# Moving all of GpSimd's parameter work behind the turning of the second weight

## What was changed

GpSimd's whole chain now waits for the second weight, where only its second part did. ScalarE's sines and the vector engine's reciprocal leave tile (0, 1) for the fifth tile, (1, 0). The token groups are multiplied later: the first at tile (2, 3) instead of (1, 3), the last still at (7, 1); for this, the loop over the batches begins at 2 and ends one batch earlier.

```diff
--- before.py
+++ after.py
@@ -243,17 +243,19 @@
         def group_of(g, j):
 
             if not isinstance(g, int):
-                return g - 1 if j == 3 else None
-            return {(NB - 2, 1): NB - 3, (NB - 2, 3): NB - 2, (NB - 1, 1): NB - 1}.get((g, j))
+                return g - 2 if j == 3 else None
+            return {(NB - 3, 1): NB - 5, (NB - 3, 3): NB - 4, (NB - 2, 1): NB - 3, (NB - 2, 3): NB - 2,
+                    (NB - 1, 1): NB - 1}.get((g, j))
 
         def whole(eng, tile):
 
-            for j in range(TILES):
-                tile(0, j)
-            with eng.Fori(1, NB - 2) as g:
+            for g in range(2):
                 for j in range(TILES):
                     tile(g, j)
-            for g in range(NB - 2, NBT):
+            with eng.Fori(2, NB - 3) as g:
+                for j in range(TILES):
+                    tile(g, j)
+            for g in range(NB - 3, NBT):
                 for j in range(TILES):
                     tile(g, j)
 
@@ -748,11 +750,6 @@
                 if tile00:
                     for r in range(6, KT):
                         ortho_square(r)
-                if tile01:
-
-                    act.wait_ge(base_ready, 1)
-                    act.activation(zr, tmp[0], ACT.Sin)
-                    act.activation(zi, tmp[0], ACT.Sin, scale=0.5).then_inc(sines, 1)
                 if kind == "token":
                     slot_in(0)
                     slot_out(0)
@@ -796,6 +793,11 @@
                     if not ahead:
                         slot_in(3)
                     slot_out(3)
+                if isinstance(g, int) and (g, j) == (1, 0):
+
+                    act.wait_ge(base_ready, 1)
+                    act.activation(zr, tmp[0], ACT.Sin)
+                    act.activation(zi, tmp[0], ACT.Sin, scale=0.5).then_inc(sines, 1)
                 if next_span(g, j) is not None:
                     for e in (-2, -1):
                         keep_chars(next_span(g, j), e)
@@ -1111,6 +1113,10 @@
                 if not first or j >= 2:
                     finish(i - 2, (j + 2) % 4, 1)
                 slot_in(0)
+                if isinstance(g, int) and (g, j) == (1, 0):
+
+                    dve.wait_ge(base_ready, 1)
+                    dve.reciprocal(norm[:, :], norm[:, :]).then_inc(norm_ready, 1)
                 if first and j == 1:
                     weight_scale(1)
                 col = j if text else TILES
@@ -1136,9 +1142,6 @@
                     residual(i, j, 0)
                 if first and j == 1:
                     residual(i, j, 1)
-
-                    dve.wait_ge(base_ready, 1)
-                    dve.reciprocal(norm[:, :], norm[:, :]).then_inc(norm_ready, 1)
                 if isinstance(g, int) and (g, j) == (NB - 1, 2):
 
                     dve.wait_ge(sum_spread, 3)
@@ -1270,6 +1273,7 @@
 
 
             pool.wait_ge(tok_taken, 3)
+            pool.wait_ge(w_lo[1], 2 * KT)
             flat = ein[:, :, :].rearrange("p a b -> p (a b)")
             exp(flat, flat, tmp[0][:, 0:2 * H2], tmp[1][:, 0:2 * H2], tmp[2][:, 0:2 * H2])
             dt_, ea, ai = ein[:, 0, :], ein[:, 1, :], prm[:, 0, :]
@@ -1293,7 +1297,6 @@
             pool.tensor_tensor(norm[:, :], norm[:, :], tmp[1][:, 0:H2], ALU.add).then_inc(base_ready, 1)
 
 
-            pool.wait_ge(w_lo[1], 2 * KT)
             exp(tmp[5], tmp[3], tmp[1], tmp[2], tmp[4])
 
             pool.wait_ge(sines, 1)
```

## The computation

```python
# tokens: a diagonal state-space kernel, x holds C as (channel, head, state, re/im)
dt = exp(log_dt); A = -exp(inv_A_real) + 1j * A_imag        # tiled to 128 heads
dtA = A * dt[:, None]
Cc = B * C * (exp(dtA) - 1.0) / A
K = 2.0 * einsum('chn,hnl->chl', Cc, exp(dtA[:, :, None] * arange(1024))).real   # (8, 128, 1024)
# text: characters are looked up, trigrams formed, and a decaying mean is taken over time
hdc = 0.7 * chars * roll(chars_m1, 1) * roll(chars_m2, 2) + 0.3 * chars
txt = einsum('ts,bsd->btd', M, hdc)                          # (8, 512, 1024)
h = concatenate([K, txt], axis=1)                            # (8, 640, 1024)
h = h + layernorm(h) @ (weight * block_mask).T
h = h + layernorm(h) @ (dequant(base_packed, scales) + w_ortho).T
```

## The kernel as it stood

| what | value |
|---|---|
| median of three runs | 999.97 us |
| the profiled execution | 997.17 us, span 995.5 us, granted clock 0.985 |
| TensorE matmuls busy | 917.0 us (92%) |
| vector engine busy | 728.7 us (73%) |
| ScalarE busy | 478.6 us (48%) |
| GpSimd busy | 381.0 us (38%), 492 instructions |
| GpSimd, first part of the parameters | 19.15 to 65.93 us |
| GpSimd, idle until the second weight is turned | 65.73 us |
| GpSimd, rest of the parameters and group 0 | 131.66 to 237.7 us |
| chain that ended last | TensorE 64%, vector engine 20%, ScalarE 8% |

### Profiler output for the unedited kernel

How to read it: one execution, slowest core, us unless ns; L and a number is a source line. 1 busy time by engine, 2 the same in 40 slices (tenths; PEclk the granted TensorE clock), 3 DMA queues, 4 the chain that set the end, 5 groups by cost and what they waited for, 6 DMA issues and landing times.

```text
span 995.5 us, 14416 instructions
## 1 busy us (share of the span) xinstructions
PE 917.0 (92%) x4434; PEld 453.2 (46%) x4434; DVE 728.7 (73%) x1549; ACT 478.6 (48%) x780; POOL 381.0 (38%) x492
## 2 busy tenths in 40 slices
PE   3284689999999999999999999999999999999997
PEld 2152444444544454454445445454545444444443
DVE  7978989888788778778876887797888445445342
ACT  3685554454444444454444454444544545545431
POOL 3860069995390076019205800859592000000000
PEclk9997699999999999999999999999999999999999
DMA  8841132423224341422243332333222352224412
GB/s 273 271 142 32 23 70 53 80 64 70 69 66 88 83 90 43 88 63 68 63 93 69 81 84 68 70 64 70 64 64 64 66 126 64 64 64 78 112 43 64
DMA packets 184554, 81.47 MB, mean 82 GB/s; under 512 B 171840, under 2 KB 175040, under 8 KB 184512
## 3 DMA queue, kind: packets, MB, share of 16 engines
q1 hardware_dynamic: 184512, 80.94, 34.0%
HBM read 18.00 MB, written 20.97 MB: 39 GB/s over the span
## 4 chain that ended last, share of the span: by engine, by line
PE 64%; DVE 20%; ACT 8%; issue 5%; DMA 1%; SPq 1%; DVEq 0%; ACTq 0%
PE psA L412 10%; PE psA L414 10%; PE psA L413 10%; PE psB L431 10%; PE psB L429 10%; PE psB L430 10%; DVE hrow L1034 3%; ACT z L649 3%; PE psT L449 3%; DVE s_lo L893 2%; DVE s L886 2%; ACT hrow L641 2%; DVE prod L877 1%; PE psG L404 1%; DVE prod L862 1%
## 5 line engine op out<-in xcount | busy, mean ns | idle before, releaser
L412 PE MATMUL psA<-w_hi,s_hi 128*128 128x512 f16 x640 | 243.1, 380 | 3.1 <-DVE w_lo L843 3.1
L413 PE MATMUL psA<-w_lo,s_hi 128*128 128x512 f16 x640 | 243.1, 380 | 0.0
L414 PE MATMUL psA<-w_hi,s_lo 128*128 128x512 f16 x640 | 243.1, 380 | 0.0
L429 PE MATMUL psB<-w_hi,z_hi 128*128 128x512 f16 x624 | 237.3, 380 | 2.0 <-DVE w_lo L843 1.9
L430 PE MATMUL psB<-w_lo,z_hi 128*128 128x512 f16 x624 | 237.5, 381 | 0.0
L431 PE MATMUL psB<-w_hi,z_lo 128*128 128x512 f16 x624 | 237.3, 380 | 0.0
L649 ACT ACTIVATE z<-hrow,row_mean 128x1024 f32<-128x1024 f32 x80 | 92.1, 1151 | 206.1 <-DVE row_mean L1014 109.7
L618 ACT ACTIVATE s_hi<-s 128x256 f16<-128x256 f32 x160 | 66.1, 413 | 120.4 <-DVE s L886 118.9
L1034 DVE SCALAR_TENSOR_TENSOR hrow<-h_rows_lo,rowscale,hrow 128x1024 f32<-128x1024 f16 x40 | 89.6, 2239 | 31.7 <-ACT hrow L641 31.4
L893 DVE TENSOR_TENSOR s_lo<-s,s_hi 128x256 f16<-128x256 f32 x160 | 98.7, 620 | 16.2 <-ACT s_hi L618 16.0
L1363 POOL TENSOR_TENSOR zg<-zp,ones 128x80 f32<-128x80 f32 x16 | 8.4, 525 | 254.9 <-PE psT L449 254.8
(11 more groups left out here) (205 smaller groups left out, 1245.3 us busy)
## 6 DMA issues: line engine op xcount, KB each, us to landing
out<-hrow SPq DMA_DIRECT2D x39, 512.0 KB, 3.0
tok<-in_L_attn_weight SPq DMA_DIRECT2D x8, 512.0 KB, 6.6
tok<-in_L_ffn_w_ortho SPq DMA_DIRECT2D x6, 512.0 KB, 4.2
w_hi<-in_L_ffn_base_packed SPq DMA_DIRECT2D x1, 2048.0 KB, 10.7
s<-in_L_attn_mask SPq DMA_DIRECT2D x3, 512.0 KB, 6.3
z_parts<-in_L_attn_mask SPq DMA_DIRECT2D x3, 512.0 KB, 6.4
idx<-in_x_txt SPq DMA_DIRECT2D x8, 129.0 KB, 3.2
idx<-in_x_txt SPq DMA_DIRECT2D x8, 128.0 KB, 3.5
```

The source lines that it names most:

```text
L412: pe.matmul(psA[:, h, :], hi, wh, start=(k == 0), stop=False)
L413: pe.matmul(psA[:, h, :], hi, wl, start=False, stop=False)
L414: mm = pe.matmul(psA[:, h, :], lo, wh, start=False, stop=(k == KT - 1))
L429: pe.matmul(psB[:, h, :], z_cols[0][:, k, :], wh, start=(k == 0), stop=False)
```

## Measured

Run time stayed within half a per cent, down by 0.44%.

Over 15 runs of each kernel the time went from 999.39 us to 995.1 us (medians; the changed kernel's runs lie between 991.81 and 997.05 us). The ratio is 0.9956, 95% interval [0.9943, 0.9968]: 4.3 us faster, inside the predicted range and a little better than the 997 us that were forecast. The profiled execution took 993.39 us, span 991.7 us, clock 0.986. In the changed kernel a line of the program bears a number that is 2 or 3 higher than before.

A forecast was written before the change was run, and what follows sets the result against it. TensorE was taken to bound the kernel from about 132 us on, the vector engine's chain before. About 4 us removed early, less 1 us net for moved work, gave about 3 us: 997 us, range 990 to 1001.5.

The forecast's parts named there:

- The head start in the weight preparation: Weight-preparation rounds: without GpSimd beside them, the vector engine's masking, scan and coefficient instruction save about 2 us, all on the chain.
- The sines and the table reload: Tile that turns the second weight: removing ScalarE's sines saves a 1.28 us square-root table reload, and the reciprocal 0.5 us.
- The charge for the same work beside the first tiles: GpSimd's 46.8 us now run between 130 and 177 us; wide instructions there last longer, charged at 1 us net.
- the opening stretch: First tiles: the first 27 us of moved GpSimd work are narrow and disturb little, so this stretch may even gain.
- The token groups: Groups need 37 us each with 43 us between them in the crowded part; no TensorE wait for them was seen.
- The feared stall: Fifth tile: vector engine, there from about 178 us, waits some 8 us for GpSimd, passed to TensorE; would bring 1005 us.
- The first group: Exponentials, token parameters and the first token group were to end near 285 us instead of 238.

## Looking back

### Why the prediction was right, and where it was not

- **Main cause.** The changed kernel is 4.3 us faster (999.39 to 995.1 us) because the sines and the reciprocal left the tile that turns the second weight and because the token groups come later. The early part of GpSimd's parameter work, whose move gave the change its name, has no share that the runs can see: with this part put back to its early place, and sines, reciprocal and groups left in their new ones, the kernel took 995.37 us, a ratio of 0.9957 to its own runs of the kernel before, against 0.9956 (uncertainty 0.2%, 2 us). The later groups alone gave a ratio of 0.9984, 1.6 us; sines and reciprocal give the rest, 0.9957 / 0.9984, about 2.7 us. While the sines stood in that tile, ScalarE had to load its square-root table again, 1.28 us, before TensorE's next gathers could go on: TensorE waited 2.84 us there before, and 1.46 us in the changed kernel.
- **The time.** 997 us with a range of 990 to 1001.5 was forecast; 995.1 us came. The direction held and the gain was 1.3 us more than the 3 us forecast. One term of the sum was wrongly put at nothing, and another, the price of the moved work, was too low and came right only as a net figure.
- **The head start in the weight preparation: right in size.** About 2 us were forecast, as the vector engine's masking of the first weight would no longer run beside GpSimd. From the first masking to the first residual addition behind the first weight the trace shows 53.10 us before and 51.27 after, 1.83 us. A masking that took 1.41 or 1.67 us beside GpSimd's wider instructions takes 1.20 in every round.
- **The sines and the table reload: right at their place.** Forecast was 1.28 us for the reload of ScalarE's square-root table plus 0.5 for the reciprocal. In the traces, the kernel with GpSimd early and all else changed begins its third tile 1.8 us ahead of the kernel with the later groups alone. What of it reaches the end is known roughly: 2.7 us by the ratios, with an uncertainty of 2 us, and 2.2 us in the two traces. This holds a side effect: GpSimd's second part needs the sines, so it stood idle for 32 us and did that work later, for which the traces leave 0.4 us net. A one-element sine put back there alone cost 2.4 us by the ratios (uncertainty 1.7 us); it lengthened an idle spell of TensorE from 1.46 to 2.73 us.
- **The charge for the same work beside the first tiles: near as a net figure, too low as a price.** It was put at 1 us net. From the first product of the third tile to that of the eighth the changed kernel takes 113.64 us and the kernel before 113.05 us, 0.6 us more. That the net figure came near is partly luck: it is the balance of a wait of 3.31 us and a fall of TensorE's clock in the changed kernel against a wait of 2.02 us and a fall in the kernel before, and the prediction worked out none of them. Against the kernel with the first part early, all else being changed, the price shows: from the third tile's first product to the end the changed kernel takes 858.3 us and that one 856.0 us, so 2.3 us, the whole head start. In the changed kernel the 3.31 us are a character gather's wait for the vector engine, near 220 us, and the clock then falls to 1.2 GHz for about eight matmuls, 1.7 us; with the first part early there are two spells of 1.59 and 1.51 us and no fall. With the first part left out the kernel took 993.02 us and showed neither the long wait nor the fall. Nor did narrow instructions make the opening stretch faster, as was thought possible: 1.7 of the 2.2 us that TensorE is busier there (41.19 of 43 us instead of 39.01) are the shorter wait at its start, which comes from moving the sines.
- **The token groups: no loss, rightly; no gain expected: this step failed.** The prediction looked for waits of TensorE for the groups themselves, saw none, and put the term at nothing. The kernel with the later groups alone is 1.6 us faster than before by the ratio (uncertainty 1.2 us). In the traces the stretch from the eighth tile's first product to the end is 2.1 us shorter in that kernel and 2.2 us in the changed one; 1.4 us of it are short waits of TensorE's character gathers, which shrink from 3.4 to 2.0 us between 240 and 650 us. (Where the groups lie closest, GpSimd starts them 46 us apart, not 43 as the prediction has it; they still fit.)
- **The feared stall did not come.** GpSimd's first part took 42.3 us in its new place, not 46.8, and ended at 173.3 us; the vector engine came to its reciprocal at 181.73 us. The first group was ready at 278 us, 7 us sooner than forecast.

What stays open: the shares of 2.7 and 1.6 us have uncertainties of 2 and 1.2 us, no run moved the sines or the reciprocal by themselves, and why a gather waits 0.4 us behind a token group is not shown.

### What to carry to other kernels

Work of a side engine that slows a leading engine is not paid for by moving it: price it at the new place too, there by the waits of the engine that bounds the kernel, here 3.31 us in one spell, with a fall of the clock behind it, instead of two spells of 1.59 and 1.51 us without. Look for table loads next to the place where one engine hands over to the next: a reload of 1.28 us passed on from ScalarE through the vector engine to TensorE almost whole, 1.27 us. When a short help moves, the chain that waits for it moves too. When a change has several parts, put each back by itself; here the part that gave the change its name was worth nothing that could be measured. And where the start varies between executions, here by 4.6 us, count from a row that all kernels share.

### What the runs showed of the hardware that was not expected

GpSimd stretches some of the vector engine's instructions and not others. In the kernel before, the subtraction that makes the low part, two tensors from SBUF, takes 0.42 us without GpSimd and 2.57 us beside a wide GpSimd instruction (here 3.38 us long); the products whose one operand comes from PSUM stay at 0.47 to 0.48 us behind it:

```profile
296.77 2.57 DVE L893 TENSOR_TENSOR s_lo<-s,s_hi 128x256 f16<-128x256 f32 x1
...
299.92 0.47 DVE L862 SCALAR_TENSOR_TENSOR prod<-psG,cs,chars 128x256 f32<-128x256 f32 x1
300.51 0.48 DVE L877 SCALAR_TENSOR_TENSOR prod<-prod,cs,psG 128x256 f32<-128x256 f32 x1
...
302.45 0.42 DVE L893 TENSOR_TENSOR s_lo<-s,s_hi 128x256 f16<-128x256 f32 x1 [0.48 <-ACT s_hi L618]
```

They do so within a wide GpSimd instruction too:

```profile
219.14 1.90 POOL L1372 TENSOR_TENSOR Ut<-U,zg 128x1024 f32<-128x1024 f32 x1
220.26 0.47 DVE L877 SCALAR_TENSOR_TENSOR prod<-prod,cs,psG 128x256 f32<-128x256 f32 x1
```

The Trainium skill, "GPSIMD Engine Reference", section "1. Specifications", says that GpSimd shares its SBUF interfaces with the vector engine, and names instructions with two SBUF inputs among those that contend; the rows agree, and so do the masking, the scan (0.69 us without GpSimd, 1.81 us at 144.55 us of the kernel before) and the building steps above, all with two inputs from SBUF.

TensorE's clock falls behind a single short spell, but not behind each: between 132 and 350 us it fell after spells of 3.31, 2.73 and 2.34 us, and after the 2.84 us spell of the kernel with the later groups, while the kernel before went through a spell of 2.84 us at 132 us at full clock and fell behind one of 2.02 us at 178 us; the kernel with the later groups went through one of 2.05 us at full clock. The fall of the kernel before:

```profile
180.53 0.41 PE L404 MATMUL psG<-hot,cb 128*128 128x258 f16 x2 [2.02 <-DVE prod L877]
...
182.01 0.63 PE L431 MATMUL psB<-w_hi,z_lo 128*128 128x512 f16 x1
182.44 0.63 PE L412 MATMUL psA<-w_hi,s_hi 128*128 128x512 f16 x1
```

Between 132 and 350 us no spell of 1.74 us or less was followed by one. In each fall about eight matmuls start 0.43 us apart instead of 0.22, which takes about 1.7 us of TensorE's time on top of the wait.
